# A quantized weight with adapters: the contraction index permuted, A loaded in contiguous runs, transposes reading with a stride, another order of the first stage

### What is the reference?

```python
# x (8, 512, 2048) f32; A (64, 2048, 16), B (64, 16, 2048); wq (8, 2048, 2048) int32
Bx = einsum('bni,bri->bnr', x, B[ids])              # one adapter for each batch
x  = x + einsum('bnr,bor->bno', Bx, A[ids])
dW = einsum('i,ijk->jk', scale * wscale, wq) + dot(scale, zp)
db = einsum('i,ij->j', scale * bscale, bq) + dot(scale, zp)
out = x + einsum('bsi,oi->bso', x, weight + dW) + (bias + db)
```

### Which lines change?

A[n] of shape (2048, 16) was read with contraction index i = k*128 + p on partition p (16 floats in a row), and is now read with i = p*16 + k (256 floats in a row). The transposes of x, V and B then take the columns p*16 + k of tile k, so that all factors share the permuted order. The tables of the first stage have new numbers; GpSimd walks through the same list; tiles of a step are placed no earlier than 12.2 units after its second row. Matmuls, sizes and the later stages' order are as before.

```diff
@@ -58,7 +58,7 @@
     out_v = out.rearrange("b (t p) o -> (b t) p o", p=P)
     w_v = weight.rearrange("(r p) i -> r p i", p=P)
     wq_v = wq.rearrange("a (r p) i -> a r p i", p=P)
-    a_v = lora_a.rearrange("n (k p) r -> n p k r", p=P)
+    a_v = lora_a.rearrange("n (p k) r -> n p (k r)", p=P)
 
     g_dram = nc.dram_tensor("g_stack", (BATCHES, 6 * RANK, OUTS), BF16).ap()
     gb_dram = nc.dram_tensor("bias_stack", (3, OUTS), BF16).ap()
@@ -82,7 +82,8 @@
         vt1 = half1[:].rearrange("p (s k o) -> p s k o", s=2, k=KB)
         vt = [vt0, vt1]
         space = half1[:].bitcast(F32)
-        a_nat = space[:, 0:D].rearrange("p (k c) -> p k c", k=KB)
+        a_raw = space[:, 0:D].rearrange("p (b e) -> p b e", b=BATCHES)
+        a_nat = space[:, 0:D].rearrange("p (b k r) -> p k b r", b=BATCHES, k=KB)
         a_abs = space[:, D:2 * D].rearrange("p (k c) -> p k c", k=KB)
         b_nat = space[:, 2 * D:3 * D]
         bt_all = half1[:, 6 * D:8 * D].rearrange("p (b k c) -> p b k c", b=BATCHES, k=KB)
@@ -208,18 +209,16 @@
 
 
 
-        X_FIRST_AT, X_EVERY = 9, 8
+        X_FIRST_AT, X_EVERY = 3.7, 8
         X_LAST_AT = 152
-        TILE_FIRST_AT, TILE_EVERY = 49, 4
-        B_STEPS = ((2, "b_abs"), (3.5, "b_scale"), (4, "b_turn"), (8, "b_lo"), (8.5, "b_out"))
-        A_STEPS = ((9.5, "a_abs"), (10, "a_sum"), (12.5, "a_scale"), (13, "a_spread"), (14.5, "a_scaled"),
-                   (16.5, "a_hi"), (20.5, "a_lo"), (22, "a_out"))
-        X_STEPS = ((0, "x_abs"), (2, "x_scale"), (2.5, "x_scaled"), (4.1, "x_turn"), (7.5, "x_lo"))
-        T_STEPS = ((7.8, "t"), (9.6, "t_parts"), (10.6, "tt"))
-        V_STEPS = ((0.5, "v_abs"), (3, "v_scale"), (3.1, "v_scaled"), (4.2, "v_turn"), (7.5, "v_lo"),
-                   (8, "v_spread"), (8.2, "v_rows"))
-        G_STEPS = ((8.9, "g"), (14, "g_parts"), (15, "g_store"))
-        TILE_STEPS = ((0, "tile"), (5, "evacuate"))
+        TILE_FIRST_AT, TILE_EVERY, TILE_AFTER_STEP = 47, 3.5, 12.2
+        B_STEPS = ((2.5, "b_abs"), (4, "b_scale"), (4.5, "b_turn"), (6.3, "b_lo"), (6.8, "b_out"), (9.3, "b_load"))
+        A_STEPS = ((5.7, "a_abs"), (6.2, "a_sum"), (8.7, "a_scale"), (9.2, "a_spread"), (10.7, "a_scaled"), (12.7, "a_hi"), (16.7, "a_lo"), (18.2, "a_out"))
+        X_STEPS = ((0, "x_abs"), (1.6, "x_scale"), (2, "x_scaled"), (3.28, "x_turn"), (6, "x_lo"))
+        T_STEPS = ((6.3, "t"), (7.92, "t_parts"), (8.82, "tt"))
+        V_STEPS = ((0.5, "v_abs"), (2, "v_scale"), (2.1, "v_scaled"), (4.7, "v_turn"), (6.5, "v_lo"), (6, "v_spread"), (6.2, "v_rows"))
+        G_STEPS = ((8.4, "g"), (11.2, "g_parts"), (12.2, "g_store"), (14.4, "stacks"))
+        TILE_STEPS = ((0, "tile"), (3, "evacuate"))
         KEEP_AT, KEEP_EVERY = 130, 2
 
         first_steps = []
@@ -238,8 +237,12 @@
         place(X_LAST_AT, X_STEPS, FIRST)
         for step in range(STEPS):
             place(2 * (step + 1) * PIECES, G_STEPS, step)
+        at = TILE_FIRST_AT
         for n in range(STEPS * FIRST):
-            place(TILE_FIRST_AT + TILE_EVERY * n, TILE_STEPS, n)
+            if n % FIRST == 0:
+                at = max(at, 2 * (n // FIRST + 1) * PIECES + TILE_AFTER_STEP)
+            place(at, TILE_STEPS, n)
+            at += TILE_EVERY
         first_steps = [(kind, i) for _, kind, i in sorted(first_steps, key=lambda s: s[0])]
 
         first_group, count = {}, 0
@@ -339,6 +342,9 @@
 
         block = ctx.enter_context(nc.Block())
 
+        def by_batch(v):
+            return v.rearrange("p k (b r) -> p k b r", b=BATCHES)
+
         def group_view(bank):
             return bank[:].rearrange("p (m c) -> p m c", m=GROUP)
 
@@ -385,8 +391,8 @@
                 n = sp.value_load(ids_sb[0:1, b:b + 1], min_val=0, max_val=lora_a.shape[0] - 1)
                 sp.dma_start(b_nat[b * RANK:(b + 1) * RANK, :],
                              lora_b[bass.ds(n, 1)].rearrange("n r i -> (n r) i")).then_inc(b_in, 16)
-                sp.dma_start(a_nat[:, :, b * RANK:(b + 1) * RANK],
-                             a_v[bass.ds(n, 1)].rearrange("n p k r -> (n p) k r")).then_inc(a_in, 16)
+                sp.dma_start(a_raw[:, b, :],
+                             a_v[bass.ds(n, 1)].rearrange("n p e -> (n p) e")).then_inc(a_in, 16)
             for r in range(ROWS):
                 load_wq(r, range(WQ_SLOTS if r == 0 else 0, AHEAD))
                 if r < ROWS - 1:
@@ -455,11 +461,6 @@
             def load_bt(b):
                 pool.dma_start(bt_flat, bt_dram[bass.ds(b, 1)].rearrange("b p c -> (b p) c")).then_inc(bt_in, 16)
 
-            pool.wait_ge(bt_out, 16)
-            load_bt(0)
-            pool.wait_ge(t_done, PER_BATCH)
-            load_bt(1)
-
             def load_first_stacks(step):
 
                 cols = slice(step * GP, (step + 1) * GP)
@@ -478,16 +479,22 @@
                 pool.wait_ge(out_ready, n + 1)
                 pool.dma_start(dst, own).then_inc(out_free[parity], 16)
 
-            load_first_stacks(0)
-            for n in range(STEPS * FIRST):
-                step, q = first_tile(n)
-                if n == PER_BATCH:
+            for kind, i in first_steps:
+                if kind == "b_load":
+                    pool.wait_ge(bt_out, 16)
+                    load_bt(0)
+                elif kind == "x_lo" and i == PER_BATCH:
+                    pool.wait_ge(t_done, PER_BATCH)
+                    load_bt(1)
+                elif kind == "keep" and i == 0:
                     pool.wait_ge(t_done, 2 * PER_BATCH)
                     load_bt(2)
-                if q == FIRST - 2 and step < STEPS - 1:
-                    load_first_stacks(step + 1)
-                cols = slice(step * GP, (step + 1) * GP)
-                store_tile(out_v[q, :, cols], n, n % 2, cols)
+                elif kind == "stacks":
+                    load_first_stacks(i)
+                elif kind == "evacuate":
+                    step, q = first_tile(i)
+                    cols = slice(step * GP, (step + 1) * GP)
+                    store_tile(out_v[q, :, cols], i, i % 2, cols)
 
             def stacks_ready(ph):
 
@@ -696,10 +703,10 @@
                                   bt_all.rearrange("p b k c -> p b (k c)")).then_inc(bt_out, 16)
                 elif kind == "a_abs":
                     act.wait_ge(a_in, 16 * BATCHES)
-                    act.activation(a_abs, a_nat, ACT.Abs).then_inc(a_absd, 1)
+                    act.activation(by_batch(a_abs), a_nat, ACT.Abs).then_inc(a_absd, 1)
                 elif kind == "a_hi":
                     act.wait_ge(a_scaled, 1)
-                    act.activation(a_first[:, 0], a_nat, ACT.Copy).then_inc(a_hi, 1)
+                    act.activation(by_batch(a_first[:, 0]), a_nat, ACT.Copy).then_inc(a_hi, 1)
                 elif kind == "a_out":
 
                     act.wait_ge(a_hi, 1)
@@ -1000,11 +1007,11 @@
                     dve.tensor_scalar(diag[:], ident[:], a_sc[:, 0:1], None, ALU.mult).then_inc(a_diag, 1)
                 elif kind == "a_scaled":
                     dve.wait_ge(a_bc, 1)
-                    spread = abc_ps.rearrange("p (k c) -> p k c", k=1).to_broadcast([P, KB, P])
+                    spread = abc_ps.rearrange("p (k b r) -> p k b r", k=1, b=BATCHES).to_broadcast([P, KB, BATCHES, RANK])
                     dve.tensor_tensor(a_nat, a_nat, spread, ALU.mult).then_inc(a_scaled, 1)
                 elif kind == "a_lo":
                     dve.wait_ge(a_hi, 1)
-                    dve.tensor_tensor(a_first[:, 1], a_nat, a_first[:, 0], ALU.subtract).then_inc(a_lo, 1)
+                    dve.tensor_tensor(by_batch(a_first[:, 1]), a_nat, by_batch(a_first[:, 0]), ALU.subtract).then_inc(a_lo, 1)
                 elif kind == "terms":
                     r, n = i
                     v_terms(r, (n, n + 1), v_other if r % 2 else v_nat[:])
@@ -1190,9 +1197,9 @@
             def group(g, bank, src, m):
 
                 pe.wait_ge(tr_free, g + 1)
+                by_tile = src[:].rearrange("p (c k) -> p k c", k=KB)
                 for i in range(GROUP):
-                    k = m * GROUP + i
-                    last = pe.transpose(tr[bank][:, i * P:(i + 1) * P], src[:, k * P:(k + 1) * P], ident[:])
+                    last = pe.transpose(tr[bank][:, i * P:(i + 1) * P], by_tile[:, m * GROUP + i, :], ident[:])
                 last.then_inc(tr_done, 1)
 
             def v_spread(r, pieces):
```

### What does the profiler show before the change?

The page is one execution under the profiler, slowest core; times in us unless marked ns, Lnnn a source line. Parts: engine busy times, 40 slices in busy tenths (PEclk is TensorE's granted clock), DMA queues, the critical chain, the costliest instruction groups (busy, mean ns, idle before and its releaser), DMA issues.

```text
span 1673.1 us, 23989 instructions
## 1 busy us (share of the span) xinstructions
PE 1499.6 (90%) x8946; PEld 837.3 (50%) x8946; DVE 1001.7 (60%) x1650; ACT 529.6 (32%) x824; POOL 332.0 (20%) x394
## 2 busy tenths in 40 slices
PE   0436889899999999999999999999999999999996
PEld 0425768787545554455445554443444444444442
DVE  2889877713667666776522222999666656666650
ACT  1545522322443444435413331223222222222210
POOL 0000121222102111121201211772122121222211
PEclk9557999999999999999999999998999999999998
DMA  9888888853787778877522333221222222223210
GB/s 214 296 300 316 298 306 300 285 222 131 291 296 279 247 261 318 294 282 259 218 97 102 129 117 112 81 92 53 96 99 95 77 95 77 82 84 106 97 64 25
DMA packets 108344, 300.83 MB, mean 180 GB/s; under 512 B 34795, under 2 KB 40637, under 8 KB 97122
## 3 DMA queue, kind: packets, MB, share of 16 engines
q1 hardware_dynamic: 77042, 190.10, 33.8%
q10 hardware_dynamic: 18032, 71.70, 11.5%
q0 software_dynamic: 13184, 37.86, 6.1%
HBM read 226.44 MB, written 73.18 MB: 179 GB/s over the span
## 4 chain that ended last, share of the span: by engine, by line
PE 60%; DMA 13%; DVE 12%; issue 6%; ACT 3%; DVEq 1%; SPq 1%; ACTq 1%; POOL 0%; POOLq 0%
PE tr L1369 17%; PE acc L1296 16%; PE acc L1369 13%; DMA wq_sb<-in_wq 11%; PE acc L1280 5%; PE tr L1195 3%; DVE v_nat L897 2%; PE g_ps L1213 2%; DMA x_nat<-in_x 2%; ACT xf L600 2%; DVE half L897 1%; DVEq L866 1%; DVE xf L1086 1%; PE tr L1375 1%; DVE xf L1084 1%
## 5 line engine op out<-in xcount | busy, mean ns | idle before, releaser
L1296 PE MATMUL acc<-vt,xt 128*128 128x512 f16 x2304 | 529.2, 380 | 0.0
L1296 PEld LDWEIGHTS acc<-vt,xt 128*128 128x128 f16 x2304 | 223.3, 98 | 237.0 <-issue 3.3
L897 DVE SCALAR_TENSOR_TENSOR v_nat<-wq_sb,coef,v_nat 128x1024 f32<-128x1024 int32 x192 | 244.2, 1299 | 60.7 <-DMA wq_sb<-in_wq 59.1
L477 POOL TENSOR_TENSOR out_sb<-out_sb,v_inv 128x512 f32<-128x512 f32 (+1 forms) x88 | 96.5, 1096 | 617.4 <-ACT out_sb L665 617.3
L1369 PE MATMUL tr<-vt,wq_sb 128*128 128x512 f16 x672 | 152.0, 383 | 7.9 <-POOL vt L538 7.9
L564 POOL TENSOR_TENSOR xt<-xt,v_inv 128x512 f32<-128x512 f32 x56 | 70.7, 1262 | 399.2 <-ACT xt L817 398.6
L1369 PE MATMUL acc<-half,wq_sb 128*128 128x512 f16 x672 | 149.6, 379 | 0.0
L877 DVE TENSOR_TENSOR xt<-tr,xt 128x512 f16<-128x512 f32 x104 | 69.5, 687 | 114.0 <-ACT xt L607 113.9
L1280 PE MATMUL acc<-vt,half 128*128 128x256 f16 x1152 | 134.1, 279 | 2.0 <-ACT out_sb L665 2.0
L1280 PEld LDWEIGHTS acc<-vt,half 128*128 128x128 f16 x1152 | 114.7, 100 | 18.1 <-ACT out_sb L665 2.6
L1369 PEld LDWEIGHTS tr<-vt,wq_sb 128*128 128x128 f16 x672 | 66.1, 98 | 89.5 <-issue 11.6
(11 more groups left out here) (177 smaller groups left out, 1821.6 us busy)
## 6 DMA issues: line engine op xcount, KB each, us to landing
wq_sb<-in_wq SPq DMA_DIRECT2D x256, 512.0 KB, 6.4
x_nat<-in_x ACTq DMA_DIRECT2D x29, 1024.0 KB, 7.3
xt_parts<-xt ACTq DMA_DIRECT2D x26, 1024.0 KB
wq_sb<-xt_parts SPq DMA_DIRECT2D x42, 512.0 KB, 4.2
out<-out_sb POOLq DMA_DIRECT2D x56, 256.0 KB, 3.1
out<-xt POOLq DMA_DIRECT2D x56, 256.0 KB, 2.7
v_nat<-in_weight SPq DMA_DIRECT2D x12, 1024.0 KB, 5.0
v_nat<-xt_parts SPq DMA_DIRECT2D x14, 512.0 KB, 4.2
```

The lines of the kernel that those rows point to most:

```text
L477: pool.tensor_tensor(own, own, v_inv[:, cols], ALU.mult).then_inc(out_ready, 1)
L897: dve.scalar_tensor_tensor(dst, wq_sb[:, n % WQ_SLOTS, :], coef[:, 0, a:a + 1], dst, ALU.mult, ALU.add).then_inc(wq_used, 1)
L1296: pe.matmul(bank[:], xt[:, slot, px, k, :], vt[half][:, pv, k, col:col + TILE], start=(k == 0 and s == 0), stop=False)
```

### How long did it take before?

| | before |
|---|---|
| time, median of 3 runs | 1670.06 us (1668.22 to 1677.34) |
| profiled execution, its own time / span | 1674.61 us / 1673.1 us |
| TensorE matmul busy | 1499.6 us, 90% |
| VectorE / ScalarE / GpSimd busy | 1001.7 / 529.6 / 332.0 us |
| mean granted TensorE clock | 0.955 |
| DMA packets | 108344, of them under 512 B 34795 |

### Did it help?

Run time went up by 0.6%.

The changed kernel is slower: 1686.94 us (1675.00 to 1691.52, 7 runs) against 1675.49 us for the kernel before in the same comparison (1668.22 to 1679.36), a ratio of 1.006 with an interval of 1.0037 to 1.0082. The profiled execution took 1675.00 us (span 1673.5 us) and is the fastest of the seven; the profiled execution of the kernel before took 1674.61 us. So this pair of profiles shows the mechanism, but not the loss of a typical run.

The account below looks back on a forecast made before the run. The prediction held the kernel bound, where the change acts, by what feeds VectorE, mostly waits for quantized weights. Gains of 9, 7 and 7 us made 23 us at best, taken as 18: 1652 us, between 1626 and 1684.

Parts of the forecast that it names:

- A's contiguous load, 9 us: First stage, 25 to 50 us: with A's runs 1 KB long, the bytes missing against 332 GB/s are worth 9 us.
- the issuing of the sixteen small transfers: Early loads of A: issuing sixteen small transfers was expected to stay as it was; no size given.
- The new order, 14 us of gain: First stage: filling DMA holes gives 7 us from raising the 0.78 share, 7 us from 150 us to stage end.
- What is gained is kept: Behind the first stage TensorE is full, so the time gained in the first stage stays gained.
- The strided weight load as the main danger: 496 transposes behind the first stage: load doubles from 141 ns and shows, 69 us, about 1721 us; one chance in seven.

### Why was the prediction wrong?

**Main cause.** The new order started the tiles of a step 12.2 units after the step's second row (15 in the first step), where the kernel before had 17; a unit is the time of one piece of the weight, about 2.3 us. The last product of a tile, the stacked one, needs G = V A, which goes out to DRAM and comes back: about 20 us from the end of G's product (213.2 us) to the landing of the stacks (233.3 us), with two tiles, 10.6 us, to fill them. TensorE waited 20.1 us in three places, against 3.9 us before. Worse, each engine works through its list in order, and the next row of weights came behind the wait: behind the evacuation of a finished tile on ScalarE (25.2 and 25.3 us of standing at the third and fourth steps) and behind a further tile on TensorE. The Trainium skill says of that order, in "PSUM — Partial Sum Buffer", section "Engine vs sequencer instructions", that the queues of ScalarE, VectorE and GpSimd are strict FIFO and that matmuls start in program order. This trace agrees: ScalarE stood 25.15 us at one evacuation, until 233.8 us, while a row complete since 222.8 us waited behind it.

The last row of the first stage came at 340.2 us instead of 329.0. With the tiles put back to 17 units, and nothing else changed, the kernel took 0.9945 of the time before, against 1.006; with the early tiles but stacks that did not wait for G (and without the adapter and bias terms in that stage), 0.991. In these traces the change is 18.3 us behind the kernel with the tiles at 17 units at the last row, and 14.6 of these arise in the two rows right behind the waits for G, the sixth and the eighth. How the loss divides between ScalarE's and TensorE's standing stays open: with all evacuations, or the first two of a step, moved behind the next row's scaling, the kernel still took 1.0058 and 1.0031 of the time before.

**A's contiguous load, 9 us: right in size, and partly by luck.** The forecast took all bytes missing from 25 to 50 us against the 332 GB/s of the next stretch, and held that the issuing of the sixteen small transfers stays as it is. The load and the strided transposes with the old order saved 8.7 us (1666.63 against 1675.36 us; 5 to 12 us by the interval). But in that kernel's trace the stretch reached 264 GB/s, not 332, which by the same sum is worth 4 us, and the issuing did not stay: the last load of A went out at 28.0 us instead of 34.2.

**The new order, 14 us of gain: the step that failed.** The prediction read holes in the DMA share (0.78 to 0.80) as room that another order would fill, without asking what the reordered pieces wait for. The new order alone cost 0.93%, 13.9 us by the medians (1689.23 against 1675.36 us). The profile before held the warning: TensorE already waited 3.9 us, at one step, for the stacks, so the tiles of that step had no slack against G's round trip. The size of a unit follows from the rows: from the first row (66.2 us) to the eighth (329.0 us) are 7 * 16 units, 2.3 us each, so 4.8 units earlier are some 11 us at a step, as an estimate. The tables also put G's split and store 2.8 units earlier, and the wait grew by less than that estimate: 16.2 us over three steps.

**The rest of the order: no gain shown.** With the tiles at 17 units the whole change (0.9945) stands where the contiguous load stands alone (0.995). Earlier x blocks, and shorter distances between the steps of a row, moved waits about and gained no time that these runs can tell. Only with stacks that do not wait for G was the time lower, 1658.06 us against 1666.63 with the contiguous load alone; the intervals of the two ratios still overlap (0.9881 to 0.9939 and 0.9931 to 0.997), and the kernel before had a wait for G of its own.

**"What is gained is kept" behind the first stage: right.** The phases behind it took 716 to 719 us in the traces of these three kernels (719.1 before, 716.3 after, 718.6 with the contiguous load and the strided transposes alone).

**The strided weight load as the main danger: wrong.** The prediction feared that the load would double and show, 69 us over the 496 transposes behind the first stage. It did lengthen, from 141 to 193 ns, but this is little more than a third of a doubling, and it overlaps the matmuls beside it: those 496 loads kept the load path busy for 73.0 instead of 60.6 us, while their matmuls took 77.8 instead of 76.2 us (median 277 instead of 273 ns). The Trainium skill says in "Advanced Engine Details and Errata", section "SBUF Cachelines", that reads which each touch a different 16-byte line pay a penalty. The weight load agrees with it; the time of the kernel does not show it. The prediction's main way to the slow side was thus the wrong one, and its 1652 us (1626 to 1684) missed 1686.94 us.

### What carries over to other kernels?

When a list is tightened, look first at what makes a round trip, here a product that is stored to DRAM and loaded again (20 us in this kernel): count the work that is placed between its start and its use, and compare that with the trip's length. Where engines work through lists in order, look at what stands behind a wait and not only at its length: with the tiles put back to 17 units TensorE still waited 17.0 of the 20.1 us, and the kernel took 1666.72 us against 1686.94. What the remaining 17.0 us cost is not settled (1658.06 us without any wait for G, with intervals that overlap). And a wait of a few microseconds, seen once in the profile before, was here the sign that the slack in that place was already used up.

### What did the runs show of the hardware?

In these traces the cost of the strided weight load depends on the clock. At a granted clock of 0.50 (1.2 GHz), sixteen loads took 3.27 us contiguous (kernel before, from 102.46 us) and 3.28 us strided (changed kernel, from 106.46 us); at 1.00 (2.4 GHz) they took 1.73 us (from 376.53 us) and 1.89 us (from 390.87 us). The records of neighbouring loads overlap, so a group takes less than the sum of its loads. Over the 496 transposes behind the first stage, at a granted clock of 0.99 to 1.00, the loads were busy for 60.6 us contiguous and 73.0 us strided, and the matmuls for 76.2 and 77.8 us. So reading in steps of 64 bytes lengthened the load only at the higher level, 2.4 GHz, and all but hid behind the matmuls even there.
